# Software-pipelined gated delta attention on eight cores: loop order, tile offsets and PSUM banks laid out anew, projections issued in halves, corrections in three steps, level-5 moves whole

### Which function is being tuned?

```python
h = _layernorm(x, axis=-1) * (1 + ca) + sa          # adaLN; x is (2, 2048, 256)
# inside the attention block, H = 32 heads of 128
q = _short_conv(h @ wq, conv_q); k = _short_conv(h @ wk, conv_k); v = _short_conv(h @ wv, conv_v)
g = -jnp.exp(A_log)[:, None] * jax.nn.softplus(h @ f_a @ f_b + dt_bias)
beta = jax.nn.sigmoid(h @ b_w)
def step(St, inp):                                   # over all tokens, one state for each head
    qt, kt, vt, gt, bt = inp
    St = St * jnp.exp(gt)[..., None]
    err = jnp.einsum('bhk,bhkv->bhv', kt, St)
    St = St + bt[..., None, None] * kt[..., None] * (vt - err)[..., None, :]
    return (St, jnp.einsum('bhk,bhkv->bhv', qt, St))
og = o * sigmoid(h @ g_a @ g_b); o = rmsnorm(og) * onorm_w
x = x + o @ wo                                       # then two feed-forward blocks
```

### What was edited?

The loop order of all four engines, the tile to which each operation belongs (its offset from i) and the PSUM bank of nearly every product are new. `bank[BK[name]]` becomes `bk(name, t)`, which could give even and odd tiles different banks, though both entries of every pair are equal. The two weight halves of each projection, and of the output product, are now issued apart, with other products between them. The corrections of the convolution on GpSimd take three operations in place of five, the level-5 moves of VectorE and ScalarE take all 128 partitions at once, and some semaphores are gone. The second weight loads wait on the second halves.

```diff
-            ctmp = sb(mid, "ctmp", [P, 3, 3])
+            prod = sb(mid, "prod", [P, 3, 3, 3])
...
+            def bk(name, t):
+                return bank[BK[name][t % 2]]
...
-                    def project(n_, t):
+                    def project(n_, k, t):
...
-                        for k in range(KD):
-                            mm = eng.matmul(bank[BK["p" + "qkv"[n_]]][:, first:], w_qkv[t % 2][:, n_, k, :],
-                                            hn[:, k, tok], start=(k == 0), stop=(k == KD - 1))
-                        mm.then_inc(ev[name], 1)
+                        mm = eng.matmul(bk("p" + "qkv"[n_], t)[:, first:], w_qkv[t % 2][:, n_, k, :],
+                                        hn[:, k, tok], start=(k == 0), stop=(k == KD - 1))
+                        tell(mm, "proj" + "qkv"[n_] + ("2" if k else ""))
```

The order of TensorE in one step, written as a list of product and tile (waits left out; "full only" is for the last 32 tiles):

```diff
-errors0 i+1, Z6 i+1, L1 i+2, Y6 i+1, Z1 i+2, L2 i+2, solve0 i+1, project_z i+4,
-state0 i+1, (gate i+1, full only), Y1 i+2, L3 i+2, errors1 i+1, (out_product i), Z2 i+2,
-solve1 i+1, L4 i+2, Y2 i+2, state1 i+1, project_v i+4 (both halves), errors2 i+1, L5 i+2,
-key_sums i+3, Z3 i+2, solve2 i+1, state3 i, Y3 i+2, state2 i+1, L6 i+2, Z4 i+2, errors3 i+1,
-(output0), Y4 i+2, (output1), solve3 i+1, (output2), turn_keys i+2, (output3),
-(project_q i+4), turn_values i+3, Z5 i+2, project_k i+4 (both halves), (diagonal i+3),
-L0 i+3, Y5 i+2, (out_sums i+1)
+project_v.0 i+4, (gate i+1), L3 i+2, (project_q.0 i+4), Z2 i+2, state0 i+1,
+(project_q.1 i+4), L4 i+2, Y2 i+2, errors1 i+1, project_z i+4, Z3 i+2, solve1 i+1,
+(out_product.0 i), project_v.1 i+4, state1 i+1, Y3 i+2, key_sums i+3, errors2 i+1, L5 i+2,
+Z4 i+2, (output0), solve2 i+1, Y4 i+2, state3 i, (output1), state2 i+1, L6 i+2, (output2),
+errors3 i+1, Z5 i+2, turn_keys i+2, solve3 i+1, (out_product.1 i), (output3),
+turn_values i+3, project_k.0 i+4, (diagonal i+3), L0 i+3, Y5 i+2, project_k.1 i+4, L1 i+3,
+Z6 i+2, (out_sums i+1), errors0 i+2, Z1 i+3, Y6 i+2, L2 i+3, Y1 i+3, solve0 i+2
```

```diff
@@ ScalarE, VectorE: level 5
-                            for h in range(2):
-                                rw = quarter(2 * h + 1)
-                                x_ = eng.activation(Zm[5][rw, :, :], ps[rw, :, :], ACT.Copy)
+                            x_ = eng.activation(Zm[5][:, :, :], ps[:, :, :], ACT.Copy)
...
-                            for h in range(2):
-                                rw = quarter(2 * h)
-                                x_ = eng.tensor_tensor(Am[5][rw, :, :], ps[rw, 0, :, :], nd_[rw].to_broadcast([QUART, C, QUART]), ALU.mult)
+                            x_ = eng.tensor_tensor(Am[5][:, :, :], ps[:, 0, :, :], nd_.to_broadcast([P, C, QUART]), ALU.mult)
@@ GpSimd: corrections
-                        eng.tensor_tensor(nx, hnew[:, l_:, 0:3], w_[:, :, 0:1].to_broadcast([P, 3 - l_, 3]), ALU.mult)
-                        eng.tensor_tensor(ctmp[:, l_:, 0:2], hnew[:, l_:, 1:3], w_[:, :, 1:2].to_broadcast([P, 3 - l_, 2]), ALU.mult)
-                        eng.tensor_tensor(ctmp[:, l_:, 2:3], hnew[:, l_:, 2:3], w_[:, :, 2:3], ALU.mult).then_inc(ev["c0"], 1)
+                        windows = bass.AP(h_.tensor, h_.offset, [list(h_.ap[0]), [6, 3 - l_], [1, 3], [1, 3]])
+                        eng.tensor_tensor(prod[:, l_:, :, :], windows, w_.unsqueeze(2).to_broadcast([P, 3 - l_, 3, 3]), ALU.mult).then_inc(ev["c0"], 1)
                         after(eng, "c0", t)
-                        eng.tensor_tensor(nx[:, :, 0:2], nx[:, :, 0:2], ctmp[:, l_:, 0:2], ALU.add).then_inc(ev["c1"], 1)
+                        eng.tensor_tensor(nx, prod[:, l_:, :, 0], prod[:, l_:, :, 1], ALU.add).then_inc(ev["c1"], 1)
                         after(eng, "c1", t)
-                        eng.tensor_tensor(nx[:, :, 0:1], nx[:, :, 0:1], ctmp[:, l_:, 2:3], ALU.add).then_inc(ev["corr"], 1)
+                        eng.tensor_tensor(nx, nx, prod[:, l_:, :, 2], ALU.add).then_inc(ev["corr"], 1)
```

More of the change, by code:

```diff
@@ L745, in turn_keys @@
                         for c in range(C):
-                            mm = eng.transpose(bank[BK["pkt"]][:, chunk(c)], KB[:, chunk(c)], ident[:, :])
+                            mm = eng.transpose(bk("pkt", t)[:, chunk(c)], KB[:, chunk(c)], ident[:, :])
                         mm.then_inc(ev["ktr"], 1)
                     def out_sums(t):
[L750 to L757, removed]
@@ new lines, in out_sums, with out_product @@
+                        eng.matmul(bk("ZS", t)[:, :], ones[:, :], zq[:, :], start=True, stop=True).then_inc(ev["zss"], 1)
+                    def out_product(k, t):
+                        if k == 0:
+                            eng.wait_ge(wo_in[t % 2], 16 * ((t - FULL0) // 2 + 1))
+                        mm = eng.matmul(bank[AO + k][:, :], w_o[t % 2][:, k * P:(k + 1) * P], z[:, :],
+                                        start=(head(t) == 0), stop=(head(t) == HTOT - 1))
+                        tell(mm, "outp" + ("2" if k else ""))
@@ new lines, in step @@
+                    def step(i):
+                        if on(i + 4):
+                            after(eng, "vt3", i + 3)
+                            project(2, 0, i + 4)
+                        if full(i + 1):
+                            after(eng, "up1", i + 2)
+                            gate(i + 1)
+                        if on(i + 2):
+                            after(eng, "gq2", i + 2)
+                            after(eng, "gk2", i + 2)
+                            level(3, i + 2)
+                        if has_q(i + 4):
+                            after(eng, "kt3", i + 3)
+                            project(0, 0, i + 4)
+                        if on(i + 2):
+                            after(eng, "tr1", i + 2)
+                            after(eng, "tanh", i + 1)
+                            z_product(2, i + 2)
@@ L795, in step @@
                             state(0, i + 1)
-                        if full(i + 1): gate(i + 1)
+                        if has_q(i + 4): project(0, 1, i + 4)
                         if on(i + 2):
-                            after(eng, "qev1", i + 2)
-                            y_product(1, i + 2)
+                            after(eng, "gq3", i + 2)
+                            after(eng, "gk3", i + 2)
+                            level(4, i + 2)
                         if on(i + 2):
-                            after(eng, "gk2", i + 2)
-                            after(eng, "gq2", i + 2)
-                            level(3, i + 2)
+                            after(eng, "zc2", i + 2)
+                            y_product(2, i + 2)
                         if on(i + 1):
@@ L867, in step @@
                             errors(3, i + 1)
-                        if full(i + 1): output(0, i + 1)
                         if on(i + 2):
-                            after(eng, "zc4", i + 2)
-                            y_product(4, i + 2)
-                        if full(i + 1): output(1, i + 1)
+                            after(eng, "tr4", i + 2)
+                            after(eng, "qev5", i + 2)
+                            z_product(5, i + 2)
+                        if on(i + 2):
+                            after(eng, "gk6", i + 2)
+                            turn_keys(i + 2)
                         if on(i + 1):
@@ L1078, in step @@
                         if full(i + 2): query_squares(i + 2)
+                        if on(i + 2):
+                            after(eng, "z2", i + 2)
+                            take_z_product(2, i + 2)
                         if full(i + 3):
@@ L1136, in step @@
                         if full(i + 2):
+                            after(eng, "lev5", i + 2)
+                            after(eng, "qasm", i + 2)
+                            take_query_level5(i + 2)
+                        if full(i + 2):
                             after(eng, "lev6", i + 2)
                             take_query_level6(i + 2)
+                        if on(i + 4):
+                            after(eng, "uexp", i + 4)
+                            softplus_round(i + 4)
+                        if on(i + 2):
+                            after(eng, "z5", i + 2)
+                            take_z_product(5, i + 2)
                         if on(i + 1):
@@ L1264, in step @@
                             grow_keys(5, i + 2)
-                        if on(i + 2): total(5, i + 2)
-                        if on(i + 2):
-                            after(eng, "lvl6", i + 2)
-                            after(eng, "tot6", i + 2)
-                            grow_keys(6, i + 2)
+                        if full(i + 2): place_query(i + 2)
                         if on(i + 3):
@@ L1285, in step @@
                             add_query_squares(i + 1)
+                        if on(i + 3):
+                            after(eng, "lvl1", i + 3)
+                            grow_keys(1, i + 3)
                     for i in range(-4, TILES):
@@ L1459, in step @@
                             clip_z(i + 4)
```

(34 more changed lines are left out.)

612 lines of the change are left out of this document (271 added, 341 removed), and 9 rows, old and new, of the table BK.

### What did one profiled run look like?

How to read it: one execution, slowest core, us unless ns; L and a number is a source line. 1 busy time by engine, 2 the same in 40 slices (tenths; PEclk the granted TensorE clock), 3 DMA queues, 4 the chain that set the end, 5 groups by cost and what they waited for, 6 DMA issues and landing times. The chain is left out here.

```text
span 3242.1 us, 169702 instructions; the slowest of 8 cores (3202.2 to 3242.1 us)
## 1 busy us (share of the span) xinstructions
PE 3014.4 (93%) x75464; PEld 2120.7 (65%) x75464; DVE 2475.5 (76%) x6153; ACT 2142.3 (66%) x4955; POOL 1790.6 (55%) x3162
## 2 busy tenths in 40 slices
PE   6799999999999999999999999999999999999977
PEld 4476667766666766666676666666666666666643
DVE  3687788887788877777787777879888888887621
ACT  3566677776667766666676666766777777776521
POOL 1365566665566655555565555656666666665400
PEclk9788999998899998988998988989999999998788
DMA  6000000000000000000000000000100000000000
GB/s 138 27 18 18 17 20 20 22 19 18 19 18 20 20 20 16 20 22 24 23 26 22 25 24 23 26 23 28 29 28 28 28 28 28 28 28 20 9 1 7
DMA packets 140917, 79.17 MB, mean 24 GB/s; under 512 B 27536, under 2 KB 138640, under 8 KB 140192
## 3 DMA queue, kind: packets, MB, share of 16 engines
q1 hardware_dynamic: 139632, 66.16, 7.4%
q0 software_dynamic: 560, 2.16, 0.2%
HBM read 67.76 MB, written 0.52 MB: 21 GB/s over the span
## 5 line engine op out<-in xcount | busy, mean ns | idle before, releaser
L1209 POOL TENSOR_TENSOR KB<-KB,tot 128x256 f32<-128x256 f32 x768 | 521.7, 679 | 874.4 <-PE bank L676 585.4
L623 PE MATMUL bank<-hn,w_qkv 128*128 128x512 f32 (+1 forms) x1280 | 649.8, 633 | 5.1 <-ACT lnk L964 2.6
L1296 DVE SCALAR_TENSOR_TENSOR acc<-bank,HP,acc 128x511 f32<-128x511 f32 (+2 forms) x864 | 636.7, 737 | 14.0 <-ACT hnew L930 3.1
L1349 DVE TENSOR_TENSOR QKF<-QKF,tot 128x256 f32<-128x256 f32 (+1 forms) x768 | 596.2, 776 | 3.9
L623 PEld LDWEIGHTS bank<-hn,w_qkv 128*128 128x128 f32 x1280 | 242.6, 216 | 180.0 <-issue 169.1
L923 ACT ACT_TABLE_LOAD x261 | 334.9, 1283 | 13.1 <-PEq L56 8.5
L1023 ACT ACTIVATE U<-bank,nD 128x128 f32<-128x128 f32 x512 | 188.1, 367 | 221.4 <-PE bank L732 221.3
L1334 DVE TENSOR_TENSOR Am<-bank,DM 128x64 f32<-128x64 f32 x640 | 141.5, 221 | 212.6 <-PE bank L676 198.6
L1184 POOL TENSOR_TENSOR r<-zc,u 128x512 f32<-128x512 f32 x128 | 162.8, 1272 | 250.6 <-DVE u L1308 250.6
L720 PE MATMUL bank<-invT,Zm 32*32 32x16 f32 x16384 | 246.5, 183 | 55.9 <-issue 54.1
L1364 DVE SCALAR_TENSOR_TENSOR R<-vT,rn,bank 128x128 f32<-128x128 f32 x512 | 169.9, 332 | 152.2 <-PE bank L728 148.5
(11 more groups left out here) (228 smaller groups left out, 6522.8 us busy)
## 6 DMA issues: line engine op xcount, KB each, us to landing
w_qkv<-in_L_attn_wv_dram SPq DMA_DIRECT2D x128, 128.0 KB, 2.1
w_qkv<-in_L_attn_wk_dram SPq DMA_DIRECT2D x128, 128.0 KB, 2.1
w_fb<-in_L_attn_f_b_dram SPq DMA_DIRECT2D x128, 64.0 KB, 1.8
w_qkv<-in_L_attn_wq_dram SPq DMA_DIRECT2D x64, 128.0 KB, 2.1
w_o<-in_L_attn_wo_dram SPq DMA_DIRECT2D x32, 128.0 KB, 2.1
w_s<-in_L_attn_w_dram SPq DMA_DIRECT2D x3, 1024.0 KB, 12.1
xs<-in_L_attn_x_dram POOLq DMA_DIRECT2D x1, 2048.0 KB, 16.1
w_gb<-in_L_attn_g_b_dram SPq DMA_DIRECT2D x32, 64.0 KB, 1.8
```

The source lines that it names most:

```text
L623: mm = eng.matmul(bank[BK["p" + "qkv"[n_]]][:, first:], w_qkv[t % 2][:, n_, k, :], hn[:, k, tok], start=(k == 0), stop=(k == KD - 1))
L1209: eng.tensor_tensor(e_, e_, t_.to_broadcast([P, GROUP // (2 * m), m]), ALU.mult).then_inc(ev[f"gk{s}"], 1)
L1296: tell(eng.scalar_tensor_tensor(dst, bank[BK["p" + x_]][:, 0:GROUP - sh], w_, dst, ALU.mult, ALU.add), f"{x_}t{j}")
L1349: tell(eng.tensor_tensor(o_, o_, t_.unsqueeze(1).to_broadcast([P, nf, GROUP // (2 * m), m]), ALU.mult), f"gq{s}")
```

### What were the times without the change?

| | us |
|---|---|
| median of 3 executions | 3263.25 (3246.72 to 3263.55) |
| the profiled execution: its time | 3243.87 |
| the profiled execution: its span (core 2, the slowest) | 3242.1 |
| TensorE matmuls busy | 3014.4 (93%) |
| VectorE busy | 2475.5 (76%) |
| ScalarE busy | 2142.3 (66%) |
| GpSimd busy | 1790.6 (55%) |
| spans of the eight cores | 3202.2 to 3242.1 |
| mean granted TensorE clock of the eight cores | 0.916 to 0.931 |

### Faster or slower?

The edit saved 5.3% of the run time.

The kernel after takes 3087.06 us (3082.75 to 3091.74, four executions), the kernel before 3260.47 us (3246.72 to 3263.55, four). The ratio is 0.9467, with a 95% interval of 0.9431 to 0.9503: 5.3% or about 173 us faster. The profiled execution took 3091.74 us, with a span of 3090.0 us on its slowest core, core 7 (before: 3242.1 us, core 2). The mean granted clock of the eight cores is 0.955 to 0.968 (before 0.916 to 0.931). Executions in which the cores of one die ran at a lower clock than the others and took longer are left out of every ratio.

A forecast was written before the change was run, and what follows sets the result against it. The prediction took TensorE to bound the loop, with only clock to win: 80 us of about 249 us lost in halo tiles, and the undisturbed tile nearly unchanged. From 3263 this gave 3180 us, range 3040 to 3300.

The forecast's parts named there:

- The step that TensorE bounds the loop and the other engines' savings bring nothing directly: Whole loop: TensorE busy 584 of 595 us (full), 2169 of 2310 us (halo); GpSimd and level-5 savings credited nothing directly.
- The step that falls follow runs of small products, which the halves break up: Halo tiles: falls to 1.2 GHz follow small products; interposed halves shorten longest runs from about 5 to 4 us.
- so I expect about a third of the 249 us back: 80 us: Halo tiles: 2.7 us a tile over the undisturbed 18.96, about 249 us in all; fewer falls return 80 us.
- The rival that TensorE would wait for banks or halves, or that the full tiles would begin to fall, and the kernel become slower: All 128 tiles: 1 us more each, nothing won back, about 3390 us; chance of slower by over 0.5%: 0.23.

### Why was the prediction too small by half?

**The outcome and its cause.** The change made the kernel 5.3% faster, 3260.5 to 3087.1 us. The main cause is that TensorE's clock falls to 1.2 GHz less often in the 96 tiles that only carry the state (halo tiles): 499 falls on eight cores before, 163 after. Over 92 of these tiles on the slowest core, 367 us at half clock became 150, which gives back about 109 us. Another 32 us are stops of TensorE that went away or became shorter, most of them waits for its next instructions. Together they make the 136 us won in these tiles.

**The step that TensorE bounds the loop and the other engines' savings bring nothing directly.** Borne out: an undisturbed halo tile took 18.96 us before and 18.9 us after, with two GpSimd operations fewer and the level-5 moves whole. No run undid these two parts alone. But a run that kept them, with the new order and all projection halves put together, was as slow as the kernel before (ratio 1.0004), so they don't bring the gain by themselves.

**The step that falls follow runs of small products, which the halves break up.** Right, and only a part. In the kernel before, 160 of 499 falls came with no stop of TensorE over 0.3 us before them, after the stretch from the key projection to the decay projection. In the kernel after there are 19. Putting the key halves together again brought 182 of them in all and cost 61 us. Adding a useless full-array product to the old order in that stretch left 1, and cost nothing in all (ratio 0.9986) although it is work. The Trainium skill, page "TensorE: Matmul & The Clock Gate", Part 1, puts it that "the default state is throttled, and activity releases the throttle", and warns of idle gaps. Here a TensorE busy for 1.96 of 2 us fell to half clock all the same, because what it ran used little of the array.

**What the prediction did not see: TensorE waits for instructions.** The other 339 falls had a stop of TensorE over 0.3 us just before them, mostly inside a run of tiny matmuls (one of 2.24 us after 29 of 32), with no releaser in the profile. These stops are instruction supply. Count TensorE's matmuls and weight loads in blocks of 256: all 541 that lie inside a run of like products come after the same record, the 187th, of a block of 256, and end 1.2 to 1.7 us after a 16 KB packet of the instruction queue has landed, and there is one such packet for each of these blocks (599). Such a stop often takes the clock with it: counting those between different products too, a fall followed 250 of 598 of them (42%), and 8% of the passages of the same place without one. Making the key sums ahead of them in 4 products in place of 16 cut the gaps from 614 to 259 and the falls behind a gap from 339 to 174, while those without one rose from 160 to 261, as the sparse stretch then made them. With the extra full-array product as well, the old order came to a clock of 0.96 and 761 us at half clock on eight cores, against 2560; so the two causes hide each other, and taking away both saved 1799 us at half clock, where the extra product alone saved 652 and the key sums alone 765. By the Trainium skill, page "Runtime: NRT & Kernel Launch", section "Instruction fetch mechanics", fetching is hidden because issue is slower than the refill; the measurement differs, with stands of up to 2.5 us, landings at least 3.2 us apart and blocks used up in 3.4 us.

**The failed step: "so I expect about a third of the 249 us back: 80 us".** The mechanism named was right and its size wrong. What the halo tiles lost was 267 us (2011 us are 92 tiles, not 93) and half of it came back, 136 us. The third was estimated from the length of the longest run of small products, about 5 us down to about 4 us, as if the number of falls went with length. The length was near (4.9 to 3.4 us), the inference was not: once a full-array half stood in the middle, nearly all falls of that kind went (160 to 19). And the falls behind a stop, the larger kind, were not in the sum at all; they went from 339 to 144. So the 80 us stood for 136, and the time came out at 3087 in place of 3180 us.

**The rival that TensorE would wait for banks or halves, or that the full tiles would begin to fall, and the kernel become slower.** The kernel after has no such waits to speak of, and its full tiles have a clock of 1.00, but the fear was sound. The same split of the key projection in the old order made TensorE wait 0.91 us in nearly every tile and was 5.2% slower. With ScalarE and VectorE reordered to take that wait away it was still 1.0% slower: the falls behind stops stayed, and 56 falls lasted over 15 us against 3. That the dense run used to end them sooner is not shown. And the new order with all halves put together is as slow as the kernel before (ratio 1.0004), partly by waits: its undisturbed halo tile is 0.8 us longer than with the halves apart. So splitting the key projection in the old order does not give the gain, and the new order without the splits does not either; the order is laid out around the halves.

**What stays open.** Which single move of the new order made the stands for instructions rarer and shorter (598 with 551 us before, 510 with 306 us after) was not tried. As far as the runs show it is not the splitting of the projections: with all halves put together in the new order there were 173 with 91 us, though that kernel also waits more for other engines, which gives the supply time. Some 21 us between the two profiled spans' difference (152 us) and that of the medians (173 us) is spread of the kernels. The 0.81 clock of the last tiles before (30.76 us a tile against 26.55) appears on some cores of either kernel; the Trainium skill, page "TensorE: Matmul & The Clock Gate", Part 1, tells of a limiter at 13/16 of full speed, and no run here tests it.

### What carries over to other kernels?

Where TensorE is busy and the granted clock still falls, look at what the products before each fall use of the array, not at idle time, and put pieces of the large products inside the runs of small ones. Look for "issue" stops in the middle of a run of like, tiny matmuls, and hold them against the packets of the instruction queue: if they keep their place in a count of 256 instructions, fewer and larger instructions there may be worth more than their own time. Where two causes bring the same loss, take both away in one run before judging either. Splitting a product moves the moment when its result can be taken out, so the engines that drain it must be reordered with it, and the waits that it fills or makes are to be counted.

### What did the runs show of the hardware?

TensorE's instructions come in packets of 16 KB, one for 256 records, landing never less than 3.0 us apart in the halo tiles of any of the ten kernels. All 4074 stops over 0.3 us inside runs of like products there come after the 187th record of a block, and 4072 end 1.15 to 1.72 us after a packet has landed. A full-array product that nothing reads, 0.4 us a tile in 96 tiles, left the time where it was (ratio 0.9986). Thirty-two records of 32-column products over one column took about 0.5 us, and eight of 128-column ones doing the same took 1.05 us (a full tile 26.55 against 27.3 us), and the kernel with the eight was faster (ratio 0.9896). In the three kernels with the old order and the key halves apart, many falls ended late: 114 of 529, 41 of 520 and 56 of 380 lasted over 15 us, against 3 of 499 in the kernel before. In the new order, also with the halves apart, it is 2 of 163, so the split alone does not do it.
